# Causal masks of a fused layer: constant rows for the upper quarter, one mask product for all heads of a bank, maxima over two banks

### Which function is being tuned?

```python
scores = jnp.einsum('bhqd,bhkd->bhqk', Q, K) / math.sqrt(Dh)
causal = jnp.tril(jnp.ones((T, T), dtype=bool))
scores = jnp.where(causal, scores, jnp.finfo(scores.dtype).min)
attn = jax.nn.softmax(scores, axis=-1)
y = jnp.einsum('bhqk,bhkd->bhqd', attn, V)
```

### What was edited?

Eight rows are added to `qs` and `ks` between the 48 rows of parts and the three of the maxima. Row n of `qs` is -1e30 in the first 64 tokens of tile n and 0 elsewhere; row n of `ks` is 1 in the last 64 tokens of tile n and 0 elsewhere. Their product masks the upper right quarter of each diagonal block, in the maxima and in the scores. What stays to be masked are two triangles of 64 by 64, each by one matmul of 64 columns per head. In the maxima such a matmul covers all heads of a bank at once, and a `max` task now takes two neighbouring banks, one for the even and one for the odd heads, with one reduction over both. `SEQUENCE` is rewritten to suit: it has 304 `max` tasks instead of 608, in another order among the rest (its lines are left out here). The constant rows are made at the start by VectorE and ScalarE and brought to their place by DMA.

```diff
-KE = KQ + 3
+KM = KQ + NT
+KE = KM + 3
...
-            units += [(i, k0, w, list(range(h + e, h + 2 * n, 2)))
-                      for h in range(half * H // 2, (half + 1) * H // 2, 2 * n) for e in range(2)]
+            units += [(i, k0, w, range(j, j + n)) for j in range(half * PAIRS // 2, (half + 1) * PAIRS // 2, n)]
...
+PAIRED = ("scores", "max")
...
-            if t[0] == "scores":
+            if t[0] in PAIRED:
                 n = min(range(NRING - 1), key=lambda n: max(age[n:n + 2]))
                 bank[key] = [n, n + 1]
...
-        step_qk = sb("step_qk", [P, P], BF16)
-        step_kq = sb("step_kq", [P, P], BF16)
-        ones = sb("ones", [3, P], BF16)
+        step_qk = sb("step_qk", [P, HALF], BF16)
+        step_kq = sb("step_kq", [P, HALF], BF16)
...
+            sp.wait_ge(extra_made, 5)
+            for hh in range(2):
+                r = HALF * hh + KQ
+                for to, of in ((qs[r:r + NT, 0], q_extra), (ks[r:r + NT + 3, 0], k_extra)):
+                    for c in range(NC):
+                        src = of[:, c * TPC:(c + 1) * TPC, :].rearrange("p n t -> p (n t)").unsqueeze(1)
+                        sp.dma_start(to[:, c], src.to_broadcast([of.shape[0], PAIRS, CHUNK])).then_inc(extra_stored, 16)
...
+            unit = ident[0:NT, 0:NT].unsqueeze(2).to_broadcast([NT, NT, HALF])
+            for to, first in ((q_extra, MASKED), (k_extra, 0.0)):
+                a_.activation(to[0:NT, :, 0:HALF], unit, ACT.Copy, scale=first).then_inc(extra_made, 1)
+                a_.activation(to[0:NT, :, HALF:P], unit, ACT.Copy, scale=float(first == 0.0)).then_inc(extra_made, 1)
...
-                    v.tensor_reduce(pmax[:, it, k0 // CHUNK, heads[0]:heads[-1] + 1:2],
-                                    bank_of(t)[:, 0:w * len(heads)].rearrange("p (h w) -> p h w", w=w),
+                    v.tensor_reduce(pmax[:, it, k0 // CHUNK, 2 * pairs[0]:2 * pairs[-1] + 2]
+                                    .rearrange("p (j e) -> p e j", e=2),
+                                    pair_of(t)[:, :, 0:w * len(pairs)].rearrange("p e (j w) -> p e j w", w=w),
                                     axis=AX.X, op=ALU.max).then_inc(ring_copied_vector, 1)
...
-                for s, h in enumerate(heads):
-                    r0 = HALF * (h % 2)
-                    r = slice(r0, r0 + KQ)
-                    ins = t_.matmul(bank[:, s * w:(s + 1) * w], qs[r, b % 2, it // TPC, h // 2, it % TPC * P:(it % TPC + 1) * P],
-                                    ks[r, b % 2, k0 // CHUNK, h // 2, 0:w], start=True, stop=not diag)
-                    if diag:
-                        r = slice(r0, r0 + HALF)
-                        t_.matmul(bank[:, (s + 1) * w - P:(s + 1) * w], step_eye[r, HALF:HALF + P], step_qk[r, :],
-                                  start=False, stop=False)
-                        ins = t_.matmul(bank[:, (s + 1) * w - HALF:(s + 1) * w], step_eye[r, 0:P],
-                                        step_qk[r, 0:HALF], start=False, stop=True)
+                for s, j in enumerate(pairs):
+                    for e in range(2):
+                        r = slice(HALF * e, HALF * e + KM)
+                        ins = t_.matmul(banks[:, e, s * w:(s + 1) * w],
+                                        qs[r, b % 2, it // TPC, j, it % TPC * P:(it % TPC + 1) * P],
+                                        ks[r, b % 2, k0 // CHUNK, j, 0:w], start=s == 0,
+                                        stop=s + 1 == len(pairs) and not diag)
+                if diag:
+                    for half in range(2):
+                        for e in range(2):
+                            r = slice(HALF * e, HALF * (e + 1))
+                            out = banks[:, e, 0:w * len(pairs)].rearrange("p (j w) -> p j w", w=w)
+                            at = w - P + HALF * half
+                            ins = t_.matmul(out[:, :, at:at + HALF], step_eye[r, HALF * (1 - half):HALF * (1 - half) + P],
+                                            step_qk[r, :].unsqueeze(1).to_broadcast([HALF, len(pairs), HALF]),
+                                            start=False, stop=half == 1)
...
-                    for e in range(2):
-                        r = slice(HALF * e, HALF * (e + 1))
-                        t_.matmul(banks[:, e, q0:q0 + HALF], step_eye[r, HALF:HALF + P], step_kq[r, HALF:P],
-                                  start=False, stop=False)
-                    for e in range(2):
-                        r = slice(HALF * e, HALF * (e + 1))
-                        ins = t_.matmul(banks[:, e, q0:q0 + P], step_eye[r, 0:P], step_kq[r, :],
-                                        start=False, stop=True)
+                    for half in range(2):
+                        for e in range(2):
+                            r = slice(HALF * e, HALF * (e + 1))
+                            at = q0 + HALF * half
+                            ins = t_.matmul(banks[:, e, at:at + HALF], step_eye[r, HALF * (1 - half):HALF * (1 - half) + P],
+                                            step_kq[r, :], start=False, stop=half == 1)
```

More of the change, by code:

```diff
@@ L104 @@
 SEQUENCE = """
[L105 to L159, removed]
@@ L160 @@
-max keep mlp scores*2 mlp sim pairs negate spread max spread max*2 keep max values*2 scores top scores max cand
-negmaxT weigh values scores max*2 spread rows keep mlp max load max keep scores*2 mlp max scores coef max*2 best
-down*2 total down dif max*3 values weights scores*2 down ln max*4 scores values ycopy values spread zinv values
-experts max scores max keep pairs max spread max xn weigh max sim spread y keep*3 coef spread scores gate*4
-scores top max cand max xT yT up values pairs scores max*2 dif scores up scores*2 max*2 values best max total
@@ L165 @@
-scores max ln ycopy max spread max values*2 scores swapped up spread max*2 spread scores xn weights rot zinv
-spread turned experts proj scores keep weigh scores xT rest keep values scores keep third scores keep max first
-sim max coef scores max second max cand max values max keep_parts scores swapped outT y load_parts max*2
-values*2 top scores total rot scores ycopy v max turned pairs scores first up y swapped experts turned rest
-max*3 values keep_parts scores second negmax max*2 third dif best scores*2 max spread weights swapped rot spread
@@ L170 @@
-max*3 zinv scores first values negate spread turned scores rot max*2 rest values*2 max*2 scores load_parts
-scores v ycopy sim keep weigh scores max*4 keep_parts values negmaxT cand y first scores*2 rest values keep
-scores keep top scores max spread keep coef max third scores max*2 values dif values max ycopy scores*2 y
-load_parts max pairs max scores second values max scores*2 mlp total second best weights mlp max zinv max scores
-max spread experts mlp spread max*6 weigh max mlp spread mlp*2 max*2 scores keep*3 max values*2 keep values
@@ L185 @@
-scores max*2 scores mlp top scores max best scores total rows mlp max weights scores zinv values cand y experts
-mlp dif max scores spread max keep mlp scores*2 mlp sim pairs negate spread max spread max*2 keep max values*2
-scores*2 top max cand negmaxT weigh values scores max*2 spread keep mlp max*2 keep scores*2 mlp rows max scores
-coef max*2 best down*2 total down dif max*3 values weights scores*2 down max*4 spread scores values ycopy values
-zinv values experts max scores max keep pairs max spread weigh max*2 sim spread y keep*3 coef spread scores
@@ L205 @@
-scores weights pairs values spread scores zinv scores keep scores weigh keep values spread values y experts
-scores*2 values spread scores*2 keep scores values*3 spread mlp coef keep scores*2 ycopy mlp*2 scores*2 total
-scores values y experts mlp scores mlp*2 scores*2 values*2 scores*3 values mlp scores*2 mlp scores values
-scores*2 values*2 ycopy values y yT proj rows outT store
+ln xn load expand xT expand weave*2 ropeT load ropeT weave*2 turned expand rot swapped setup rest third swapped
+setup first rot setup second turned setup*17 keep_parts expand ln ropeT xT first load_parts rest gate xn second
@@ new lines @@
+gate keep_parts swapped*2 third ropeT down*2 turned v turned rot load_parts up keep_parts first rot second
+rest*2 first gate down gate third second up v up max*11 negate down up negmaxT third keep_parts load_parts
+negmax load_parts sim top max best max cand zinv dif load scores weights pairs max scores weigh spread*2 max
+keep*2 rows spread keep spread keep scores*2 values cand pairs max*2 sim scores*2 top scores load values max
+best scores max*2 scores max scores max weights dif values coef negmax ycopy scores values scores*2 values
@@ new lines @@
+spread ln zinv sim negate spread*3 total xn max scores weigh keep experts max negmaxT pairs keep values cand
+keep*2 scores xT max top max*2 scores max values y max ln max best coef values scores dif keep_parts max swapped
+scores ycopy max total rot xn scores turned max rest values spread*2 weights scores max xT first zinv spread max
```

(106 more changed lines are left out.)

56 lines of the change are left out of this document (14 added, 42 removed).

### What does the profiler show before the change?

One profiled execution on the slowest core, in us unless ns is written; L12 is line 12 of the kernel. 1 busy time (PEld: TensorE's weight loads), 2 busy tenths in 40 slices (PEclk: granted clock), 3 DMA queues, 4 the chain that ended last, 5 costly groups with the idle time before them and its releaser, 6 DMA issues.

```text
span 828.7 us, 17597 instructions
## 1 busy us (share of the span) xinstructions
PE 720.3 (87%) x6108; PEld 326.6 (39%) x6108; DVE 664.7 (80%) x1672; ACT 545.3 (66%) x813; POOL 495.1 (60%) x589
## 2 busy tenths in 40 slices
PE   3957779699888899999898998999999988899896
PEld 2534334243443244444443344444444344433332
DVE  2247999687699689898898899898898889988730
ACT  2514445467685596668866795677866796759873
POOL 6314679545666476767645576767645666465750
PEclk9767799899999899999999999999999999999998
DMA  6223002110003100211002100210001100000100
GB/s 133 77 79 87 15 2 78 53 59 1 2 2 93 31 2 1 78 61 51 2 3 76 49 2 2 77 61 38 2 15 64 36 1 2 2 2 2 40 1 14
DMA packets 29138, 28.92 MB, mean 35 GB/s; under 512 B 6396, under 2 KB 27260, under 8 KB 27516
## 3 DMA queue, kind: packets, MB, share of 16 engines
q1 hardware_dynamic: 25852, 26.61, 10.2%
q10 hardware_dynamic: 3200, 1.18, 0.7%
HBM read 18.81 MB, written 8.39 MB: 33 GB/s over the span
## 4 chain that ended last, share of the span: by engine, by line
PE 31%; DVE 30%; POOL 15%; issue 10%; ACT 7%; DMA 6%; SPq 1%; DVEq 0%; ACTq 0%; POOLq 0%
DVE pmax L857 16%; POOL coef L628 6%; PE ybank L980 5%; PE ring L933 4%; PE ring L1055 4%; DVE ssum L780 4%; PE ring L955 4%; PE ring L1065 4%; POOL coef L632 3%; DMA ks<-parts_scratch 3%; PE ring L986 2%; ACT pT L746 2%; POOL ssum L601 2%; DVE coef L787 1%; PE ring L1040 1%
## 5 line engine op out<-in xcount | busy, mean ns | idle before, releaser
L857 DVE TENSOR_REDUCE pmax<-ring 128x1 f32<-128x512 f32 (+3 forms) x608 | 364.7, 653 | 52.8 <-PE ring L939 26.1
L746 ACT ACTIVATE pT<-ring 128x1024 f32<-128x1024 f32 (+3 forms) x384 | 298.4, 808 | 119.6 <-PE ring L964 61.3
L628 POOL TENSOR_TENSOR coef<-coef,ssum 128x512 f32<-128x512 f32 x128 | 170.4, 1348 | 149.9 <-DVE ssum L780 149.9
L933 PE MATMUL ring<-ks,qs 48*128 48x512 bf16 (+3 forms) x768 | 172.0, 341 | 27.3 <-DMA ks<-parts_scratch 11.5
L955 PE MATMUL ring<-qs,ks 51*128 51x512 bf16 (+3 forms) x768 | 138.7, 334 | 37.3 <-DVE pmax L857 19.6
L980 PE MATMUL ybank<-pT,vaug 128*32 128x512 f32 (+3 forms) x1536 | 153.8, 503 | 0.0
L601 POOL TENSOR_TENSOR ssum<-sim 128x512 f32<-128x512 f32 x128 | 132.0, 1063 | 0.0
L933 PEld LDWEIGHTS ring<-ks,qs 48*128 48x128 bf16 x768 | 56.3, 95 | 124.7 <-DVE pmax L857 49.0
L707 ACT ACTIVATE coef<-ssum,nbest 128x512 f32<-128x512 f32 x128 | 90.0, 717 | 19.2 <-DVE coef L792 7.3
L780 DVE TENSOR_SCALAR ssum<-ssum,best,zinv 128x512 f32<-128x512 f32 x128 | 93.4, 755 | 6.9 <-ACT coef L707 6.4
L955 PEld LDWEIGHTS ring<-qs,ks 51*128 51x128 bf16 x768 | 45.0, 93 | 135.6 <-issue 44.5
(11 more groups left out here) (122 smaller groups left out, 1015.0 us busy)
## 6 DMA issues: line engine op xcount, KB each, us to landing
parts_scratch<-parts SPq DMA_DIRECT2D x16, 384.0 KB, 2.7
qs<-parts_scratch SPq DMA_DIRECT2D x16, 192.0 KB
ks<-parts_scratch SPq DMA_DIRECT2D x16, 192.0 KB
xin<-in_L_attn_x SPq DMA_DIRECT2D x8, 256.0 KB, 10.0
qs<-parts_scratch SPq DMA_DIRECT2D x16, 128.0 KB
ks<-parts_scratch SPq DMA_DIRECT2D x16, 128.0 KB
rows<-in_L_attn_x SPq DMA_DIRECT2D x8, 256.0 KB, 3.2
out<-rows SPq DMA_DIRECT2D x8, 256.0 KB, 3.1
```

Source lines behind the costliest of these rows:

```text
L628: g.tensor_tensor(coef4[:, h, :], coef4[:, h, :], ssum[:, h, :], ALU.mult).then_inc(weighed, 1)
L746: a_.activation(pT[:, n % NPT, 2 * pr:2 * pr + 2, q0:CHUNK], pair_of(t)[:, :, q0:CHUNK], ACT.Exp, scale=SCALE).then_inc(ring_copied_scalar, 1)
L857: v.tensor_reduce(pmax[:, it, k0 // CHUNK, heads[0]:heads[-1] + 1:2], bank_of(t)[:, 0:w * len(heads)].rearrange("p (h w) -> p h w", w=w), ...
L933: ins = t_.matmul(bank[:, s * w:(s + 1) * w], qs[r, b % 2, it // TPC, h // 2, it % TPC * P:(it % TPC + 1) * P], ks[r, b % 2, k0 // CHUNK, ...
```

### What were the times without the change?

| | before |
|---|---|
| time, median of 3 | 829.99 us (828.22 to 830.77) |
| profiled execution, time | 830.49 us |
| its span | 828.7 us |
| TensorE (PE) busy | 720.3 us, 87%, 6108 matmuls |
| VectorE (DVE) busy | 664.7 us, 80% |
| ScalarE (ACT) busy | 545.3 us, 66% |
| GpSimd (POOL) busy | 495.1 us, 60% |
| chain that ended last | PE 31%, DVE 30%, POOL 15%, issue 10%, ACT 7%, DMA 6% |
| mean granted TensorE clock | 0.956 |

### Faster or slower?

Run time went down by 6.3%.

The kernel after takes 778.56 us (773.43 to 780.31 in four executions), the kernel before 829.95 us beside it: a ratio of 0.9373 (95% interval 0.9325 to 0.9421), 51.4 us less.

What follows compares the result with a forecast made beforehand. The prediction took TensorE and VectorE as joint limits, handing banks to each other. It counted 25 us of TensorE and 22 us of VectorE, let waits keep some, and took 20 us off 830: 810 us, range 790 to 828 us.

Steps and rivals of the forecast that it cites:

- the order had no term in the sum: Task order in SEQUENCE: the prediction noted that the order of all tasks is rewritten too, and gave it no microseconds.
- its 20 us: End of the kernel: both engines lose 20 to 25 us, waits keep some, so 20 us come off 830.
- VectorE: 22 us were counted: Maxima reductions on VectorE: 304 pairs merged, each giving back 0.07 us after overlap, 21 us in all; 22 us counted.
- TensorE: 25 us were counted: Mask products on TensorE: fewer columns in maxima and scores, 27 us for 65,536 alone, half with halves together; 25 us counted.
- work has to leave both engines for the end to move: TensorE about 92% and VectorE about 89% busy between 300 and 700 us; they exchange banks, neither clearly the only limit.
- The alternating heads: Maxima on TensorE: heads of a pair alternate between the row halves, which saves more; no separate size given.
- The ring: Ring of seven banks: a maximum holds two neighbouring banks until 1.2 us of VectorE are over, so fewer results are in flight.
- The strongest way to the other side: Double banks make TensorE wait 0.1 us more at 304 maxima, 30 us against 20 gained: 840 us; slower by over 0.3%: 0.14.
- The extra constant rows: Start of the kernel: a few small transfers ahead of the first maximum, perhaps 1 us.

### Why was the prediction wrong?

**The cause.** The kernel became 51.4 us faster, and 35.0 us of that come from the rewritten order of tasks: the old instructions, with their masks and single maxima, took 795.06 us in the new order and 830.08 us in the old one. In that order the masks, the products and the reductions together bring the other 16.5 us, from 795.06 to 778.56 us. The two parts are not independent. In the old order, each double maximum at the place of the first of two, the new instructions took 838.38 us, 8.3 us more than the kernel before; with the new instructions the two orders thus lie 59.8 us apart.

**The step that failed: the order had no term in the sum.** The prediction said that the order of all tasks is rewritten too, and then gave it no microseconds and no reason for that; its 20 us were made of instructions alone. For these, 20 against a measured 16.5 us was not far off, in part by luck: it credited TensorE with more than VectorE, and VectorE brought most of it. The mis-sized term is the order's, 0 against 35.0 us. What was there to be read: the kernel before had VectorE idle for 828.7 - 664.7 = 164 us and TensorE for 108, and neither was a limit all the time. Idle time of that kind is what an order can give back, though nothing in the profile said how much. With the old instructions in the new order VectorE was busy the same 663 us, and its idle time fell to 131 us. The share of GpSimd and transfers in the chain that ended last fell from 21% to 9% as well, but it is 10% in two mixed orders that took 882.35 and 859.57 us, so it does not explain the gain.

**What in the order does it** is not settled, and no single rule was found. With the instructions of the kernel before, moving each second maximum behind the first in the old order gave 843.35 us. The new places of the maxima among the old places of the rest gave 882.35 us, the old places among the new rest 859.57 us. All three are slower than the old order, so the gain was not found in one part of the list. VectorE's idle time was 131 us in the new order, 164 in the old one and 221 in the slowest mixture; why the places of the new order leave less of it was not isolated.

**VectorE: 22 us were counted, 21.0 us of busy time fell away** (664.7 to 643.7 us). Splitting each double reduction into two again cost 17.9 us of busy time and 11.9 us of time (790.43 us). The mechanism was right: merging two single maxima saves 59 ns of busy time, not the 141 ns that one instruction's duration holds over its columns, because neighbours overlap (384 single ones of 680 ns kept the engine busy for 240.8 us and not for 261). The Trainium skill, in "Vector Engine (DVE) Microarchitecture Reference", section 5.2 on measured stream behaviour, states, for integer streams, 1.0417 ns a column and about 75 ns an instruction after queue overlap. The slope agrees: double maxima over 1,024 and 768 columns took 1,215 and 950 ns, and (1215 - 950) / 256 = 1.035 ns a column. The 59 ns lie below its 75.

**TensorE: 25 us were counted, 54.7 us of busy time fell away, and they were worth little.** Of the 54.7 us, 16.4 went with the order alone (720.3 to 703.9 us) and 38.3 with the instructions. But putting the old masks back, with 18.2 us of busy time, cost about 3.9 us, which is not clear of noise. A microsecond of VectorE's busy time was worth 11.9 / 17.9 = 0.66 us here, one of TensorE's about 3.9 / 18.2 = 0.2. Both are rough: TensorE's busy time also rose by 8.0 us when only the reductions were split. They make VectorE the nearer limit in this order. The prediction said that work has to leave both engines for the end to move; VectorE's 17.9 us alone, with TensorE's matmuls unchanged, moved it by 11.9 us. The prediction treated the two engines alike, because both showed some 90% between 300 and 700 us. The share of busy time did not tell which of them mattered.

**The alternating heads saved no time.** The prediction said that heads in turn on the two halves of the rows save more. With all even heads of a task first and then all odd ones the kernel took 778.86 us, the same, and a unit of eight products and four masks took 0.45 us by the timeline against 0.46. What spares TensorE is that both halves stand in one task: with the old masks the same 6,108 matmuls kept it busy for 683.8 us in double tasks and for 703.9 us in single ones in the same order. Those 20.1 us of busy time (8 of which could be the spread just named) moved the end by little: no more than about 0.7 us is left for them in the parts below. The Trainium skill, in "TensorE: Matmul & The Clock Gate", Part 3, section "The mechanism", says that weights are loaded ahead when their row group is free, which fits the overlap. It also says that matmuls start and end strictly in program order; in this trace six products start before the first mask, where the program with the even heads first has only four ahead of it. On the starts, the measurement decides for this kernel.

**The ring did not become a bottleneck.** The strongest way to the other side was that maxima holding two of seven banks make TensorE wait, at 840 us. With double tasks, but each reduction split into two, the kernel took 790.43 us; the old instructions, with single tasks in the same order, took 795.06 us. The masks are about 3.9 us of those 4.6, so holding two banks at a time cost nothing that can be seen in an order made for it. Whether it cost something in the old order was not measured by itself.

**The parts**: 35.0 us for the order, 11.9 for the double reduction, about 3.9 for the masks, and 0.7 left over. That these make 51.5 us, against 51.4 measured, is no check: they are differences along one row of kernels, and the 0.7 us are what the others leave. The extra constant rows, counted at 1 us, were never measured alone.

### What carries over to other kernels?

When a change rewrites the order of tasks of a kernel whose busiest engine is at 87%, give the order a term of its own and a range as wide as the idle time it can reach; here the same instructions took from 795 to 882 us in five orders. Judge new instructions in an order made for them: the new instructions here gained 5.0 us on the old ones in the same unsuited places (838.38 against 843.35 us) and still lost 8 us to the kernel before. To learn which of two engines at 90% is the limit, give each some work back and look at the time, since a busy share does not tell.

### What did the hardware show that I had not expected?

Matmuls on rows 0 to 63 and on rows 64 to 127 overlapped even when six instructions of one half stood ahead of the other half's first: 2,048 columns passed in 0.45 us, against 0.85 us one after the other at 2.4 GHz, and the granted clock was 1.00 there. With single maxima one after the other, twelve instructions of one half stand ahead, and the overlap is smaller. The kernel before, also at a granted clock of 1.00:

```profile
411.60 0.23 PE L933 MATMUL ring<-ks,qs 48*128 48x128 bf16 x1
411.66 0.22 PE L937 MATMUL ring<-step_qk,step_eye 64*128 64x128 bf16 x1
411.72 0.19 PE L939 MATMUL ring<-step_qk,step_eye 64*128 64x64 bf16 x1
411.75 0.22 PE L933 MATMUL ring<-ks,qs 48*128 48x128 bf16 x1
...
411.89 0.22 PE L933 MATMUL ring<-ks,qs 48*128 48x128 bf16 x1
...
412.02 0.24 PE L933 MATMUL ring<-ks,qs 48*128 48x128 bf16 x2
```

A head with its two masks takes 0.15 us there, its 320 columns at 2.4 GHz being 0.13 us: within one half they go one after the other. The two products from 412.02 us are the fourth of this half and the first of the other one, so only one head of four is passed beside the other half. The same masks in a double task, heads in turn, again at a granted clock of 1.00:

```profile
70.13 0.23 PE L951 MATMUL ring<-ks,qs 56*128 56x128 bf16 x2
70.19 0.25 PE L960 MATMUL ring<-step_qk,step_eye 64*128 64x128 bf16 x4
70.28 0.22 PE L951 MATMUL ring<-ks,qs 56*128 56x128 bf16 x2
```

Here two heads take the 0.15 us that one took. How far ahead TensorE looks for work of the other half was not measured.
